# Second cross-attention: projections moved behind the turns, one reciprocal behind each head's take

## What was changed

A step from the third on runs its jobs in another order: first scores, value products, second scores, turns, then key, query and value projections and the projection into the residual. In steps 2 to 31 each head's reciprocal stands right behind that head's first-half take on VectorE, instead of both behind the two takes.

```diff
@@ -1449,7 +1449,7 @@
         if s < 2:
             return [*half[0], *q, *k, *v[:1], *half[1], *v[1:], *first, *second]
         most = [("project", 0, HP - 1)] if s == UNITS else []
-        return [*half[0], *most, *pv, *v, *k, *q, *y, *half[1], *first, *second]
+        return [*half[0], *most, *pv, *half[1], *first, *second, *k, *q, *v, *y]
 
     steps = [step(s) for s in range(STEPS)]
@@ -1878,7 +1878,9 @@
                             take(s, i, j[2])
                             if j[2]:
                                 least_of(s, i)
-                    if j == todo[0] and 1 <= s <= UNITS:
+                            elif s > 1:
+                                reciprocal(2 * s - 2 + i)
+                    if j == todo[0] and s in (1, UNITS):
                         reciprocal(2 * s - 2)
                         reciprocal(2 * s - 1)
                     if j[0] in ("t", "v", "q", "y") and emptier(j) == "dve":
```

## The computation

```python
kv = context @ Wkv                       # context: 1601 rows of 128, per batch entry
k, v = split(kv)
q = x @ Wq                               # x: 256 rows of 128 (layer-normed)
q, k, v = split_heads(q, k, v)           # 16 heads of 64
dots = einsum('bhnd,bhmd->bhnm', q, k) * DIM_HEAD ** -0.5
dots = dots - (1.0 - mask)[:, None, :, None] * 1e6
attn = softmax(dots, axis=-1)
out = einsum('bhnm,bhmd->bhnd', attn, v)
x = x + merge_heads(out) @ Wout + bout
```

## The kernel as it stood

| | |
|---|---|
| median of 3 runs | 694.46 us (633.04 to 699.24) |
| undisturbed execution among them | 633.04 us |
| profiled execution, its own time | 632.89 us |
| its span on the slowest core | 631.1 us |
| spans of all 8 cores | 627.6 to 631.1 us |
| PE (TensorE matmul) busy | 596.6 us, 95% |
| DVE (VectorE) busy | 449.6 us, 71% |
| ACT (ScalarE) busy | 459.8 us, 73% |
| POOL (GpSimd) busy | 298.5 us, 47% |
| PE busy in 300-340, 340-380, 380-420 | 40.00, 40.00, 40.00 us |
| PE busy in 420-460, 460-500, 500-540, 540-580 | 38.70, 40.00, 40.00, 38.74 us |
| granted TensorE clock from 300 to 580 us | 1.00 |

### Its profile

One profiled execution on the slowest core, in us unless ns is written; L12 is line 12 of the kernel. 1 busy time (PEld: TensorE's weight loads), 2 busy tenths in 40 slices (PEclk: granted clock), 3 DMA queues, 4 the chain that ended last, 5 costly groups with the idle time before them and its releaser, 6 DMA issues. The chain is left out here.

```text
span 631.1 us, 15470 instructions; the slowest of 8 cores (627.6 to 631.1 us)
## 1 busy us (share of the span) xinstructions
PE 596.6 (95%) x5602; PEld 361.9 (57%) x5602; DVE 449.6 (71%) x1084; ACT 459.8 (73%) x1308; POOL 298.5 (47%) x445
## 2 busy tenths in 40 slices
PE   7879999999999989899999999999999999999877
PEld 6433322452333356377777777777676777778635
DVE  4769999888888856866666767676676767665356
ACT  4769999899999975476776757574575758667434
POOL 2331225146344500366566564664767677753114
PEclk9999999999999999999999999999999999999879
DMA  7038621000000000100000001000000100000000
GB/s 186 22 87 214 158 54 27 21 9 1 2 2 2 2 2 6 33 3 1 3 1 3 1 2 35 2 2 1 2 3 5 32 9 2 2 1 3 2 0 18
DMA packets 19571, 15.08 MB, mean 24 GB/s; under 512 B 8052, under 2 KB 17015, under 8 KB 19368
## 3 DMA queue, kind: packets, MB, share of 16 engines
q1 hardware_dynamic: 19496, 14.09, 9.0%
HBM read 10.67 MB, written 0.26 MB: 17 GB/s over the span
## 5 line engine op out<-in xcount | busy, mean ns | idle before, releaser
L951 ACT ACTIVATE a_e<-a_score,a_neg_max 128x256 f32<-128x256 f32 (+1 forms) x416 | 190.0, 611 | 12.2 <-DVE a_neg_max L1059 12.1
L1855 DVE TENSOR_SCALAR_CACHE_REDUCE a_e<-a_score,mask_fill 128x577 f32<-128x577 f32 (+1 forms) x128 | 131.7, 1047 | 47.3 <-PE a_score L1632 47.3
L1799 POOL TENSOR_SCALAR a_e<-a_e,a_recip 128x1601 f32<-128x1601 f32 x64 | 102.0, 1604 | 115.4 <-DVE a_recip L1867 115.4
L1059 DVE TENSOR_REDUCE a_neg_max<-a_score 128x2 f32<-128x512 f32 (+1 forms) x208 | 132.3, 677 | 29.0 <-PE a_score L781 28.5
L951 ACT ACTIVATION_READ_ACCUMULATOR a_e<-a_score,a_neg_max 128x1 f32 (+1 forms) x416 | 130.6, 344 | 0.0
L1698 ACT ACTIVATE a_eT<-a_bank 128x512 f32<-128x512 f32 (+1 forms) x160 | 77.7, 534 | 45.9 <-PE a_bank L1596 45.9
L1705 ACT ACTIVATE a_e<-a_e,a_least 128x1601 f32<-128x1601 f32 x64 | 103.6, 1621 | 2.3 <-DVE a_least L1862 2.3
L1596 PE MATMUL a_bank<-ident,a_e 128*128 128x128 f32 (+1 forms) x832 | 99.4, 276 | 3.0 <-POOL a_e L1799 1.4
L1609 PE MATMUL a_bank<-a_eT,v 128*64 128x128 f32 (+1 forms) x1664 | 98.0, 275 | 0.7 <-DVE a_eT L1831 0.7
L1609 PEld LDWEIGHTS a_bank<-a_eT,v 128*64 128x64 f32 (+1 forms) x1664 | 90.2, 137 | 13.8 <-issue 12.7
L1596 PEld LDWEIGHTS a_bank<-ident,a_e 128*128 128x128 f32 (+1 forms) x832 | 89.5, 140 | 7.7 <-issue 2.6
(11 more groups left out here) (258 smaller groups left out, 692.2 us busy)
## 6 DMA issues: line engine op xcount, KB each, us to landing
a_k_op<-a_k_parts SPq DMA_DIRECT2D x28, 100.1 KB, 2.2
a_mask_i<-in_mask_BxSxS_ik SPq DMA_DIRECT2D x3, 512.0 KB, 6.6
a_mask_i<-in_mask_BxSxS_ik SPq DMA_DIRECT2D x1, 1089.0 KB, 9.6
a_ctx_rows<-in_ctx SPq DMA_DIRECT2D x2, 512.0 KB
a_wkv_in<-in_L_xattn_Wkv SPq DMA_DIRECT2D x1, 1024.0 KB
a_mask_i<-in_mask_BxSxS_ik SPq DMA_DIRECT2D x1, 577.0 KB, 9.5
a_ctx_rows<-in_ctx SPq DMA_DIRECT2D x2, 256.0 KB, 4.0
a_wq_in<-in_L_xattn_Wq SPq DMA_DIRECT2D x1, 512.0 KB
```

Source lines behind the costliest of these rows:

```text
L951: ex = nc.scalar.activation(e[n % SLOTS][0:r, i, :], score[w % SCORES][0:r, i % 2, :], ACT.Exp, bias=neg_max[n % SLOTS][0:r, i:i + 1], acc ...
L1059: nc.vector.tensor_reduce(neg_max[n % SLOTS][0:r, w % 2 * 2:w % 2 * 2 + 2], score[w % SCORES][0:r, :, :], AX.X, ALU.max, negate=True).then ...
L1799: nc.gpsimd.tensor_scalar(x, x, recip[u % SLOTS][:, 0:1], 1.0, ALU.mult, ALU.mult).then_inc(s_norm, 1)
L1855: nc.vector.tensor_scalar(e[u % SLOTS][:, w], taken(i, half), sh.mask_fill[:, b * QT + q:b * QT + q + 1], None, ALU.add, ALU.min, accum_ou ...
```

## Expected

TensorE was taken to bound the second attention, with no instruction removed. Gains and losses of -2.5 + 2 + 2 were called near zero on 633.0 us before, giving 633.5 us, range 627 to 641.

## On the chip

New time over old: 1.0037, so close to no change.

| | before | after |
|---|---|---|
| median of 7 runs | 633.04 us | 635.22 us |
| ratio after to before | | 1.0037, interval 1.0022 to 1.0052 |
| profiled execution, its own time | 632.89 us | 635.22 us |
| span of the slowest core | 631.1 us | 633.4 us |
| from the first scores to the last value product of the second attention, all 8 cores | 336.6 to 336.7 us | 338.0 to 338.2 us |

The change makes the kernel slower by 0.4%, 2.2 us by the medians, 1.4 to 3.3 us by the interval. Runs in which the cores of a die were held at a lower clock are left out of the ratio.

A forecast was written before the change was run, and what follows sets the result against it.

The forecast's parts named there:

- The steady step keeps its length: Second attention, steps of about 10 us: reciprocals some 1.2 us earlier give normalised heads at 406.7 and 408.3, turns due 407.4 and 408.9.
- What it may win: TensorE's waits in the second attention: 1.3 us for GpSimd and perhaps 1.3 us on a turned bank, at most 2.6 us.
- A preparation delays the turns: Key splits run into the next step ahead of normalising; a preparation can delay turns about half a microsecond in ten steps, some 2 us.
- The key projection waits for a turned bank: After the turns, the first key projection wants the bank of the second head's first turn: 0.1 us in some 25 steps, 2 us.
- The sum: Whole kernel: gain and two losses, -2.5 + 2 + 2, called near zero, on 633.0 us before.
- projections ahead of the second scores: Second attention: projections said to take 1.5 to 2.7 us in a step, moved behind the turns, which come due that much sooner.
- The rival: VectorE, second attention: reciprocal awaiting its exponential delays second scores, 0.5 us in thirty steps, 648 us; slower by over 2%: 0.07.

## Afterwards

### Why the prediction was right and wrong

The prediction was 633.5 us, range 627 to 641, with 0.89 on a time within 2% of before, and it called its sum of gains and losses near zero. The kernel took 635.22 against 633.04 us, slower beyond the interval of the comparison. The time lies in the range and within 2%; that the change would cost time was missed.

**The main cause.** GpSimd is late at the normalising. The new order makes a key's projection the last thing of a step, so its split by GpSimd runs into the next step, and the preparations for the last stage stand behind the splits in GpSimd's program. Split and preparation together end after the reciprocal is ready, and the turns (the transposes of the weights) wait: six times, 3.3 us by name in the trace, and once by 0.1 us; 4.1 us by the time from the start of the second scores to the turns (29.42 us against 25.36 without these waits). Shown twice: with the preparations put ahead of the splits in the changed kernel, and nothing else, it took 629.7 us and its attention 333.6 instead of 338.1 us; with the key projections alone put back ahead of the second scores, the preparations untouched, all of these waits went as well.

**"The steady step keeps its length": right.** The prediction read from the old step that reciprocals 1.2 us earlier would have the heads ready just in time for the earlier turns. In steps without a preparation ahead nothing waits: in one of them turns were due 3.84 us after the value products' start and the first head was ready 3.2 us after it. That this hangs on the reciprocals was shown by the new order alone, both reciprocals left behind the two takes: 651.7 us, waits of 0.6 to 0.7 us in nearly every step, 18.7 us by name.

**What it may win, "at most 2.6 us": right in its parts.** The prediction counted on two waits for GpSimd in the last steps, 1.3 us, and on one wait of 1.3 us on a turned bank. All three went. But the first part and some of the second come from the reciprocals, and no part of them needs the new order: the reciprocals moved alone, in the old order, took 630.7 us and shortened the attention by 2.4 us.

**A preparation delays the turns "by about half a microsecond in ten steps, some 2 us": the mechanism right, the term mis-sized.** This is the step that failed. Half a microsecond in ten steps is 5 us, and the prediction entered 2 us without a reason for the rest. Measured: six waits of 0.5 to 0.7 us and one of 0.1 us behind eleven preparations; they cost 4.1 us over steps in which GpSimd is never late, 2.7 us more than the kernel before lost at the same place. The prediction named the selection rows, the longest preparation at 1.9 us. Two of the six waits came behind these. Four came behind gate and up splits, in steps 22 to 26: three behind splits of 1.8 us in two instructions, and the longest, 0.7 us, behind one of only 0.7 us that followed a key split of 1024 rows.

**The key projection waits for a turned bank, "0.1 us in some 25 steps, 2 us": wrong.** The estimate took the second of VectorE's three copies of the turns to end too late for the next job's bank. In the step of the kernel before from which it was read, the three copies run together for 1.62 us from 410.95; shared out evenly, the second would end at 412.0. But the first copy has only 65 rows and took 0.28 us, so the second ended at 411.83, ahead of the turns' own end at 411.96. Turns to the next key projection took 3.02 to 3.05 us, as turns to scores had; and where a value projection comes next but one, four of them were late by 0.09 us. Together at most 0.6 us.

**The sum.** -2.5 + 2 + 2 is +1.5 us; the prediction called this near zero and gave a time 0.5 us above before. The attention grew by 1.4 us. That the +1.5 us came out so close is luck: one loss was 4.1 us instead of 2, the other 0.6 us instead of 2, and the gain, with the step that held the bank wait, was 2.9 us instead of 2.5; another 0.4 us went in small differences between the other jobs. Calling the sum near zero on top of this hid the one thing that it said, a small loss. (The projections ahead of the second scores were also said to take 1.5 to 2.7 us in a step; in the kernel before they take 0.8 to 3.0 us, and 5.2 us in the step with the residual's. In the step from which the earlier start of the turns was read it is 1.5 us, so that reading stands.)

**The rival, a reciprocal that waits for its exponential and holds up the second head's take, 648 us:** did not occur. In a step of the changed kernel the two exponentials' sums are there at 403.85 and 405.46, the reciprocals begin at 405.61 and 406.88, and the reciprocals moved alone made the kernel faster.

What stays open: the attention accounts for 1.4 of the 2.2 us between the medians. The rest lies in code that both kernels share, where cores of one execution differ by more than that: 1.4 to 1.6 us ahead of the attention and 2.6 to 2.8 us behind it. Between the slowest cores of the two profiled executions it is 0.7 us ahead and 0.3 us behind. Behind the attention a longer time went with a lower granted clock: core 0 of the kernel before had 1.00 in every window from 592 to 625 us and took 36.3 us, its core 5 had 0.57 from 597 to 600 and 0.66 from 605 to 615 us and took 38.9 us. No run was aimed at it.

### What to carry to other kernels

When jobs of the saturated engine are moved to the end of a step, follow their by-products: the helpers that split or copy a result move with it, and whatever stands behind them in those engines' in-order programs moves too, here ahead of the one instruction that the next step needs early. Put work without a deadline right behind the deadline just met, not just ahead of the next. And split a two-part change into its parts before keeping it: here the reciprocals were worth -2.4 us of the attention and the new order +3.8 us on top of it.

### What the runs showed of the hardware

A VectorE operation with two operands in SBUF stood still behind GpSimd. Timeline of the kernel before:

```profile
432.94 1.90 POOL L1779 TENSOR_TENSOR select<-ident 128x1024 f16<-128x1024 f32 x1
433.29 1.83 DVE L1840 TENSOR_TENSOR resid<-resid,a_yb 128x256 f32<-128x256 f32 x1
```

The addition to the residual ended 0.28 us after GpSimd's instruction. With reciprocals and preparations moved, in the old order, it met a short key split instead:

```profile
433.14 0.42 DVE L1840 TENSOR_TENSOR resid<-resid,a_yb 128x256 f32<-128x256 f32 x1
433.20 0.54 POOL L1758 TENSOR_TENSOR k<-a_k_in,k 128x65 f16<-128x65 f32 x1
```

It took 0.42 us, and now GpSimd's split, begun second, took 0.54 instead of 0.31 us. With the reciprocals alone moved the addition took 1.08 us, again 0.28 us past the end of the selection rows. The Trainium skill, "SBUF — State Buffer", section "SBUF: two separate sides", states that such a VectorE operation and a GpSimd operation that reads SBUF share a port pair under an exclusive lock, held for a whole instruction, and that the second one blocks. These rows agree in both directions: 1.83 against 0.42 us on VectorE, 0.54 against 0.31 us on GpSimd. One case does not fit as it stands: in core 5 of the changed kernel the addition began at 437.83, 0.13 us before the recorded end of the selection rows, and still took 0.42 us; whether that recorded end is late is not shown. In the kernel before, the delay held up the takes behind the addition and gave the 1.3 us wait on a turned bank: the wait was 0.6 us with the addition at 1.08 us and gone with it at 0.42 us.

A change of TensorE from projections, which use all 128 rows, to scores, which run two heads in 64 rows each, cost 0.1 us: 1.40 against 1.29 us for the same key projection, 2.2 us over 22 such changes. The Trainium skill, "TensorEngine Tiling (Array Packing)", section "Key Properties", states that a change of tiling mode drains TensorE; the 0.1 us at this change agrees. Two other changes of mode showed no such cost. Turns, which use all 128 rows as well, took 3.02 us when scores came next and 3.02 to 3.05 us when projections did; value products (two heads in 64 columns each) took 2.99 to 3.00 us whichever job came next. So what is shown is the 0.1 us between a projection and scores, and not that every change of mode costs it.
